# A fused encoder kernel: state-space products and sums moved between engines, cross-attention scores run seven pairs ahead

## The diff under test

The state-space stage: the products u x B are made by VectorE from PSUM instead of by GpSimd from a copy in SBUF that ScalarE made; B is broadcast anew for each unit. GpSimd adds the states in pairs and then in fours, and TensorE sums four tiles instead of ten. The next step sizes are made right behind the scans. Cross-attention: scores run seven slots ahead instead of five, in two pairs of banks instead of one; one shared bank serves the small uses that had three; keys and values each have three buffers and their own semaphores; the weights `wo4` and the keys lie where the copy of B was. The sums of the exponentials are turned, inverted as 112 x 16, and spread. GpSimd's units of the later layer start one quarter later.

```diff
-        b_s = sb("b_s", [P, 16, QT], pool=ssm)
+        kv_room = sb("kv_room", [P, 16, QT], pool=ssm)
...
-        wo4 = sb("wo4", [P, 4, D], pool=xat)
+        v_t = sb("v_t", [JR, 3, JC, 4 * P], pool=xat)
+        rs_s = sb("rs_s", [T, 16], pool=xat)
         e_t = sb("e_t", [P, 4, 2, JC * T], pool=xat)
         xd_end = XD[:, :, :].rearrange("p k n -> p (k n)")[:, 2048:2 * TOK]
-        nm_w = xd_end[:, 0:2 * P].rearrange("p (z n) -> p z n", z=2)
-        o_t = xd_end[:, 256:256 + 4 * T]
-        o_n = xd_end[:, 704:704 + 4 * T]
+        nm_w = xd_end[:, 0:4 * P].rearrange("p (z n) -> p z n", z=4)
...
-        k_s = enc_w0[:, 0:8 * S2].rearrange("p (z m n) -> p z m n", z=2, m=4)
-        v_t = enc_w0[:, 8 * S2:8 * S2 + 3072].rearrange("p (z j n) -> p z j n", z=2, j=JC)
+        k_s = enc_w0[:, 0:12 * S2].rearrange("p (z m n) -> p z m n", z=3, m=4)
+        wo4 = enc_w0[:, 12 * S2:12 * S2 + 4 * D].rearrange("p (k n) -> p k n", k=4)
 
...
-        RING = [("direct", (0, pair)) for pair in range(8)]
+        RING = [("b", (0, pair)) for pair in range(8)]
         for i in range(len(UNITS)):
-            RING += [("b", x) for x in copied_b(i)] + [("c", (i, pair)) for pair in range(8)]
+            RING += [("c", (i, pair)) for pair in range(8)]
+            if i + 1 < len(UNITS):
+                RING += [("b", (i + 1, pair)) for pair in range(8)]
         RING_AT = {u: n for n, u in enumerate(RING)}
...
 
                 n = RING_AT[(kind, at)]
                 if n >= 2:
-                    ring_wait(pe, *RING[n - 2])
+                    pe.wait_ge(bcast_used, n - 1)
                 i, pair = at
...
             def sum_states(i):
 
-                for pair in range(8):
-                    if pair < ADDED:
-                        pe.wait_ge(pair_added, i * ADDED + pair + 1)
-                    else:
-                        pe.wait_ge(bcast_used, 8 + 8 * i + pair + 1)
-                    if pair == 0 and i >= 1:
+                for four in range(4):
+                    pe.wait_ge(four_added, 4 * i + four + 1)
+                    if four == 0 and i >= 1:
                         pe.wait_ge(y_copied, i)
-                    for m in range(1 if pair < ADDED else 2):
-                        last = pe.matmul(ps[4][:, 0:QT], ident[:, :], st_h[:, i % 2, 2 * pair + m, :],
-                                         start=(pair == 0 and m == 0), stop=(pair == 7 and m == 1))
-                    last.then_inc(y_ready, 1)
+                    pe.matmul(ps[4][:, 0:QT], ident[:, :], st_h[:, i % 2, 4 * four, :],
+                              start=(four == 0), stop=(four == 3)).then_inc(y_ready, 1)
...
             for i, (c, q) in enumerate(UNITS):
-                if c == KC - 1 and q + 1 < NQ:
-                    pe.wait_ge(bc_split, q + 2)
-                for x in copied_b(i)[0:2]:
-                    broadcast("b", x)
+                uses = shared_uses(i)
+                first = [u for u in uses if u[0] in ("z", "bc")]
+                for kind, at in first:
+                    shared[kind](at)
                 if i >= 1:
                     sum_states(i - 1)
-                for kind, at in window_order(i):
-                    if kind == "b":
-                        broadcast("b", at)
-                    else:
-                        shared[kind](at)
+                for kind, at in uses[len(first):]:
+                    shared[kind](at)
...
                     broadcast("c", (i, pair))
+                if i + 1 < len(UNITS):
+                    pe.wait_ge(bc_split, UNITS[i + 1][1] + 1)
+                    for pair in range(8):
+                        broadcast("b", (i + 1, pair))
...
             def scan(i, half):
                 n = slice(HALF * half, HALF * (half + 1))
                 dve.wait_ge(dA_ready, 2 * i + half + 1)
-                if i == 0:
-                    dve.wait_ge(bcast_used, 4 * (half + 1))
-                else:
-                    dve.wait_ge(b_mult, 8 * (i - 1) + 4 * (half + 1))
+                dve.wait_ge(bcast_used, RING_AT[("b", (i, 4 * half + 3))] + 1)
                 h = st_h[:, i % 2, n, :].rearrange("p n k -> p (n k)")
                 dve.tensor_tensor_scan(h, dA[:, n, :, :].rearrange("p n b t -> p (n b t)"), h, 0.0,
                                        ALU.mult, ALU.add).then_inc(scan_done, 1)
+
+            def multiply_b(i, pair):
+                c, q = UNITS[i]
+                at = RING_AT[("b", (i, pair))]
+                if i >= 2:
+                    dve.wait_ge(y_ready, 4 * (i - 2) + pair // 2 + 1)
+                dve.wait_ge(bcast_ready, at + 1)
+                dve.tensor_tensor(st_h[:, i % 2, 2 * pair:2 * pair + 2, :], PS[:, 2 * (at % 2):2 * (at % 2) + 2, 0:QT],
+                                  u_f[:, c:c + 1, q * QT:(q + 1) * QT].to_broadcast([P, 2, QT]), ALU.mult)\
+                    .then_inc(bcast_used, 1)
...
                 scan(i, 0)
+                scan(i, 1)
                 if c == 0 and q + 1 < NQ:
                     split(q + 1)
-                scan(i, 1)
+                    step_sizes(2 * q + 2)
+                    step_sizes(2 * q + 3)
                 if late_uses(i):
                     dve.wait_ge(res_biased, q)
...
-                if c == 0 and q + 1 < NQ:
-                    step_sizes(2 * q + 2)
-                    step_sizes(2 * q + 3)
+                if i + 1 < len(UNITS):
+                    if i == 0:
+                        dve.wait_ge(u_done, 2)
+                    for pair in range(8):
+                        multiply_b(i + 1, pair)
...
             for i in range(len(UNITS)):
-                if i + 1 < len(UNITS):
-                    c, q = UNITS[i + 1]
-                    u2 = u_f[:, c:c + 1, q * QT:(q + 1) * QT].to_broadcast([P, 2, QT])
-                    pool.wait_ge(u_done, i + 2)
-                    for pair in range(8):
-                        pool.wait_ge(b_copied, 8 * q + pair + 1)
-                        if i >= 1:
-                            pool.wait_ge(y_ready, 8 * (i - 1) + pair + 1)
-                        pool.tensor_tensor(st_h[:, (i + 1) % 2, 2 * pair:2 * pair + 2, :],
-                                           b_s[:, 2 * pair:2 * pair + 2, :], u2, ALU.mult).then_inc(b_mult, 1)
                 if late_uses(i):
                     root_and_shift(UNITS[i][1] - 1)
-                for pair in range(ADDED):
+                for pair in range(8):
                     h0, h1 = st_h[:, i % 2, 2 * pair, :], st_h[:, i % 2, 2 * pair + 1, :]
-                    pool.wait_ge(bcast_used, 8 + 8 * i + pair + 1)
+                    pool.wait_ge(bcast_used, RING_AT[("c", (i, pair))] + 1)
                     pool.tensor_tensor(h0, h0, h1, ALU.add).then_inc(pair_added, 1)
+                    if pair % 2 == 1:
+                        h0, h1 = st_h[:, i % 2, 2 * pair - 2, :], st_h[:, i % 2, 2 * pair, :]
+                        pool.wait_ge(pair_added, 8 * i + pair + 1)
+                        pool.tensor_tensor(h0, h0, h1, ALU.add).then_inc(four_added, 1)
             root_and_shift(NQ - 1)
 
 
         kg_arg, kg_trig, kg_done, k_stored = (
...
-        PAIRS, AHEAD = B * 8, 5
-        kv_loaded, KV_0 = [z_ready, z_abs], len(UNITS)
+        PAIRS, AHEAD = B * 8, 7
+        k_loaded, K_0 = [z_ready, z_abs, bc_ready], (len(UNITS), len(UNITS), NQ)
+        v_loaded, V_0 = [bc_copied, bc_split, u_done], (NQ, NQ, len(UNITS))
...
         def xat_load(sp):
-            sp.wait_ge(b_mult, 8 * (len(UNITS) - 1))
             for i in range(2):
                 sp.wait_ge(kv_stored[i], 32 * (B // 2))
             for r in range(4):
                 sp.dma_start(k_s[32 * r + 16:32 * r + 32, :, :, :].rearrange("p z m n -> p (z m n)"),
-                             dr["ones"][0].partition_broadcast(16))\
-                    .then_inc(wo_loaded, 16)
-            for b in range(B):
-                if b >= 2:
-                    sp.wait_ge(st_ready, 8 * (b - 1))
+                             dr["ones"][0].partition_broadcast(16)).then_inc(wo_loaded, 16)
+
+            def load_keys(b):
                 heads = dr["k_all"][b].rearrange("(m r d) n -> r d m n", m=4, r=4)
                 for r in range(4):
-                    sp.dma_start(k_s[32 * r:32 * r + 16, b % 2, :, :], heads[r]).then_inc(kv_loaded[b % 2], 16)
-                if b >= 2:
-                    sp.wait_ge(av_done, 4 * (b - 1))
-                sp.dma_start(v_t[0:JR, b % 2, :, :].rearrange("p j n -> p (j n)"), dr["v_all"][b])\
-                    .then_inc(kv_loaded[b % 2], 16)
-                if b == 0:
-                    sp.wait_ge(y_copied, len(UNITS))
-                    sp.dma_start(wo4[:, :, :], dr["wo4"]).then_inc(wo_loaded, 16)
-                if b == 2:
-                    moe_load(sp)
+                    sp.dma_start(k_s[32 * r:32 * r + 16, b % 3, :, :], heads[r]).then_inc(k_loaded[b % 3], 16)
+
+            def load_values(b):
```

(151 more changed lines are left out.)

68 lines of the change are left out of this document (19 added, 49 removed).

## What the kernel has to compute

```python
def _L0_attn_ref(x, A_log, W_dt, b_dt, W_xp, b_xp, W_out, b_out):
    A = -jnp.exp(A_log)
    dt = jax.nn.softplus(x[:, :, 0:1] * W_dt[:, 0][None, None, :] + b_dt)
    BC = jnp.einsum('bld,ed->ble', x, W_xp) + b_xp
    Bm, Cm = (BC[..., :D_STATE], BC[..., D_STATE:])
    def step(state, inputs):
        dt_t, x_t, B_t, C_t = inputs
        state = exp(A * dt_t) * state + dt_t * x_t * B_t
        return (state, einsum('bdn,bn->bd', state, C_t))
    ...
def _L0_xattn_ref(x, context, Wq, bq, Wk, bk, Wv, bv, Wo, bo):
    q, k, v = (x @ Wq.T + bq), (context @ Wk.T + bk), (context @ Wv.T + bv)
    attn = softmax(einsum('bihd,bjhd->bhij', q, k) * SCALE)   # 16 heads of 16
    return einsum('bhij,bjhd->bihd', attn, v) @ Wo.T + bo
```

## Where the time went without the edit

| | before |
|---|---|
| time, median of 3 runs (lowest, highest) | 2744.46 us (2738.45, 2745.64) |
| profiled execution, its span | 2742.51 us, 2740.6 us |
| busy: PE, DVE, ACT, POOL | 2173.6, 1608.5, 734.0, 894.8 us |
| mean granted TensorE clock | 0.86 of full speed |
| the 16 scans (L682) in all | 183.8 us, from 29.3 us to some 8 us after 320.8 us |
| 90 to 150 us: DVE, POOL busy | 52.6 of 60 us, 40.0 of 60 us |
| 620 to 680 us: matmuls that read keys or values, granted clock | 538 (224 make one batch), 0.86 |
| 510 to 530 us: the same | 88, 0.64 |
| longest wait of VectorE for the layer-norm root of POOL, 390 to 800 us | 15.9 us |

### One profiled run, no edit

How to read it: one execution, slowest core, us unless ns; L and a number is a source line. 1 busy time by engine, 2 the same in 40 slices (tenths; PEclk the granted TensorE clock), 3 DMA queues, 4 the chain that set the end, 5 groups by cost and what they waited for, 6 DMA issues and landing times.

```text
span 2740.6 us, 36682 instructions
## 1 busy us (share of the span) xinstructions
PE 2173.6 (79%) x14852; PEld 1517.0 (55%) x14852; DVE 1608.5 (59%) x3034; ACT 734.0 (27%) x1387; POOL 894.8 (33%) x715
## 2 busy tenths in 40 slices
PE   7787777577669997899999999987666786767776
PEld 2333345455546665787888888776454553434532
DVE  7888835355542332455555565566399996455245
ACT  6545232223221122222222222222222221111122
POOL 7886349916300002343534434332200002110000
PEclk9888878788778998899999999998767657888987
DMA  4212233111110001000100100100331010400000
GB/s 135 80 47 85 76 61 105 35 52 46 41 38 30 1 1 73 1 1 1 60 1 1 60 1 1 45 1 1 90 68 34 26 30 24 95 0 0 1 0 27
DMA packets 63592, 101.22 MB, mean 37 GB/s; under 512 B 32361, under 2 KB 56930, under 8 KB 62210
## 3 DMA queue, kind: packets, MB, share of 16 engines
q1 hardware_dynamic: 63426, 98.90, 12.5%
HBM read 78.39 MB, written 20.50 MB: 36 GB/s over the span
## 4 chain that ended last, share of the span: by engine, by line
PE 58%; DVE 23%; POOL 7%; DMA 4%; ACT 4%; issue 3%; SPq 0%; POOLq 0%; DVEq 0%; ACTq 0%
PE PS L1422 8%; PE PS L1438 7%; PE PS L1178 4%; DVE st_h L682 4%; DVE top L2176 3%; PE PS L1157 3%; DVE w_s L2185 3%; PE PS L1339 3%; DMA enc_w<-v_all_scratch 3%; PE PS L884 2%; PE PS L2062 2%; DVE ln_st L265 2%; PE PS L2052 2%; PE PS L1367 2%; DVE XD L1039 2%
## 5 line engine op out<-in xcount | busy, mean ns | idle before, releaser
L284 POOL TENSOR_SCALAR ln_ve<-ln_mv 128x2 f32<-128x2 f32 (+1 forms) x91 | 20.2, 222 | 1491.4 <-DVE ln_mv L268 1491.2
L884 PE MATMUL PS<-enc_w,q_s 32*112 32x375 f32 x512 | 144.8, 604 | 120.3 <-DVE XD L1039 64.3
L1614 DVE TENSOR_TENSOR p_x<-PS,cols 128x1024 f32<-128x1024 f32 x112 | 129.3, 1217 | 147.6 <-PE PS L1384 147.6
L1676 POOL TENSOR_TENSOR q_x<-q_f,cols 128x2048 f32<-128x2048 f32 x56 | 208.7, 3746 | 9.7 <-ACT q_f L1534 9.7
L1039 DVE TENSOR_REDUCE XD<-PS 112x2 f32<-112x750 f32 x128 | 120.3, 940 | 140.0 <-PE PS L884 140.0
L682 DVE TENSOR_TENSOR_SCAN st_h<-dA,st_h 128x3584 f32<-128x3584 f32 x16 | 183.8, 11512 | 0.0
L1007 ACT ACTIVATE e_t<-PS 125x672 f32<-125x672 f32 x128 | 93.5, 730 | 287.0 <-PE PS L897 287.0
L774 POOL TENSOR_TENSOR st_h<-b_s,XD 128x896 f32<-128x896 f32 x56 | 166.3, 3005 | 8.1 <-PE PS L492 6.8
L884 PEld LDWEIGHTS PS<-enc_w,q_s 32*112 32x112 f32 x512 | 51.9, 200 | 162.7 <-DVE XD L1039 97.3
L1242 DVE SCALAR_TENSOR_TENSOR XA<-PS,gate_w,XA 112x256 f32<-112x256 f32 x128 | 61.9, 484 | 135.4 <-PE PS L1178 135.4
L1946 PE MATMUL PS<-dg,e_p 112*125 112x112 f32 x384 | 83.9, 415 | 66.1 <-ACT dg L2130 66.1
(11 more groups left out here) (351 smaller groups left out, 4905.5 us busy)
## 6 DMA issues: line engine op xcount, KB each, us to landing
v_all_scratch<-v_st SPq DMA_DIRECT2D x16, 750.0 KB
enc_w<-v_all_scratch SPq DMA_DIRECT2D x16, 750.0 KB
t_ring<-k_scratch SPq DMA_DIRECT2D x8, 784.0 KB, 12.2
enc_w<-in_enc_w SPq DMA_DIRECT2D x2, 3072.0 KB, 10.6
wc<-in_enc_w SPq DMA_DIRECT2D x2, 3072.0 KB, 10.7
k_all_scratch<-k_st SPq DMA_DIRECT2D x16, 375.0 KB
enc_w<-k_all_scratch SPq DMA_DIRECT2D x64, 93.8 KB
ctx_k<-in_ctx SPq DMA_DIRECT2D x16, 281.2 KB
```

Of the source, the lines that this page charges most:

```text
L884: ins = pe.matmul(ps[a][0:T, 0:S2], q_s[h, m, b * T:(b + 1) * T], k_s[h, b % 2, m, :], start=True, stop=True)
L1614: last = dve.tensor_tensor(p_x[:, m, :, :, :], ps[1][:, m * P:(m + 1) * P].rearrange("p (h i) -> p h i", i=16).unsqueeze(2) .to_broadcast( ...
L1676: last = pool.tensor_tensor(q_x[:, c, :, :].rearrange("p t (h i) -> p t h i", i=16), q_f[:, k % 2, c, :].rearrange("p (t i) -> p t i", i=1 ...
```

## Expected

VectorE was taken to bound the state-space stage, and waits, with no engine full, cross-attention. 2744 - 15 - 10 - 96 = 2623 us; predicted 2625 us, range 2575 to 2675.

## On the chip

New time over old: 0.9608, so faster.

The kernel takes 2635.09 us (median of 4 runs, 2629.68 to 2639.79) against 2742.63 us of the kernel before on the same chip (4 runs). The ratio is 0.9608, with a 95% interval of 0.9583 to 0.9633: 107.5 us less. The profiled execution, the slowest of the four, spans 2638.0 us, 102.6 us less than the profiled one of before (2740.6 us).

What follows compares the result with a forecast made beforehand.

Steps and rivals of the forecast that it cites:

- State-space stage, forecast 15 us: State-space stage, where VectorE decides: products moved from GpSimd to VectorE, with shorter windows on TensorE and ScalarE, take 15 us off.
- The trade: State-space stage: about 62 us lost in scans come back, 56 multiplies on VectorE add 60 us; alone even.
- GpSimd's adds: State-space stage: twelve adds per unit, about 14 us, fit under sixteen multiplies (17 us), so scans should run undisturbed.
- The 15 us on top: State-space stage: shorter windows on TensorE and ScalarE, whose waits show as VectorE gaps, give 15 us beyond the even exchange.
- Keys loaded before the stage ends: End of the state-space stage: the first keys load before it ends, 10 us less.
- Cross-attention, forecast 96 us: Cross-attention: reciprocal, value-load waits and half-clock stretches go; a batch falls from about 25 to 19 us, 16 x 6 us.
- the loop of shifted scores and exponential: Cross-attention: it stays because its banks are still single, at about 1.8 us a slot.
- The slower case: Whole kernel: GpSimd's adds still run into scans and the shared bank eats the cross-attention gain; about 2800 us, chance slower 0.04.
- The layer-norm root: Cross-attention: the root on GpSimd, for which VectorE waited 15.9 us once, comes earlier too.

## Afterwards

### Why the prediction was right, and where its terms were off

The main cause of the 107.5 us: cross-attention lost its waits, once a batch and once a slot. The 128 exponentials span 339.8 us instead of 411.7, and TensorE is without work for 17.0 us of that time instead of 116.5. The state-space stage gave another 24.8 us. VectorE's scans no longer stand behind GpSimd's products there, but the multiplies that VectorE took over cost nearly as much, so most of the 24.8 us are smaller gains around that trade.

The forecast was 121 us less in all, and 107.5 us came. The total is closer than its parts: one came out 10 us larger than forecast, one 9 us and one 24 us smaller, and the profiles show 4.6 us less in the later stages, which no term stood for.

**State-space stage, forecast 15 us, measured 24.8 us.** The trade came out as said: scans 62.8 us less (183.8 to 121.0), 56 multiplies 58.7 us more, so it gave 4.1 us. GpSimd's adds fitted under the multiplies; no scan was over 7.617 us. The 15 us on top, put down to shorter windows on TensorE and ScalarE, had no sum behind them. What showed in their place were VectorE's small operations, no longer beside GpSimd's products (0.61 instead of 1.21 us for one of them, about 7 us in all), and 12 us less waiting for the output projection, whose cause was not isolated. That GpSimd and VectorE hold each other up was also seen when a stream of GpSimd products that nobody needed was added: an add of 1.13 us then took 8.32 us, and the kernel was 73 us slower.

**Keys loaded before the stage ends, forecast 10 us, measured 1.3 us.** This step failed. The stretch between the stages was not waiting for keys: in the kernel before, the first scores started at 371.76 us, released by ScalarE's copy of the queries, and not by a load:

```profile
371.76 0.89 PE L884 MATMUL PS<-enc_w,q_s 32*112 32x375 f32 x4 [0.72 <-ACT q_s L992]
```

The projection, the queries and their copies fill that stretch in both kernels.

**Cross-attention, forecast 96 us (25 to 19 us a batch), measured 71.9 us (25.7 to 21.2).** The forecast had the waits end and the loop of shifted scores and exponential stay, at 1.8 us a slot. That mechanism held, the size of a batch didn't: the forecast 19 us were 14.4 us of loop (8 slots of 1.8) and 4.6 us for everything else; the measured 21.2 are 15.3 (8 slots of 1.91) and 5.9. The changed kernel's timeline, one batch at the higher clock (2.4 GHz); exponentials, the output projection, and one start of shifted scores (L871):

```profile
601.02 0.73 ACT L988 ACTIVATE e_t<-PS 125x672 f32<-125x672 f32 x1 [1.18 <-PE PS L871]
...
603.37 0.73 ACT L988 ACTIVATE e_t<-PS 125x672 f32<-125x672 f32 x1 [1.62 <-PE PS L871]
...
605.28 0.73 ACT L988 ACTIVATE e_t<-PS 125x672 f32<-125x672 f32 x1 [1.18 <-PE PS L871]
...
605.80 1.98 PE L919 MATMUL PS<-enc_w,XD 128*112 128x256 f32 x8
...
608.77 0.73 ACT L988 ACTIVATE e_t<-PS 125x672 f32<-125x672 f32 x1 [2.76 <-PE PS L871]
...
610.68 0.73 ACT L988 ACTIVATE e_t<-PS 125x672 f32<-125x672 f32 x1 [1.18 <-PE PS L871]
...
611.55 0.33 PE L871 MATMUL PS<-q_s,enc_w 32*125 32x112 f32 x1
...
612.59 0.73 ACT L988 ACTIVATE e_t<-PS 125x672 f32<-125x672 f32 x1 [0.71 <-PE PS L871]
...
618.86 0.73 ACT L988 ACTIVATE e_t<-PS 125x672 f32<-125x672 f32 x1 [1.18 <-PE PS L871]
```

An undisturbed slot takes 1.91 us (610.68 to 612.59; forecast 1.8, before 2.03). It is the loop: the exponential ends at 611.41 us and frees its banks, the shifted scores start at 611.55 and run for 0.92 us, and the next exponential starts at 612.59. In 68 of the 128 slots the shifted scores start within 0.16 us of the exponential's end. In the others TensorE's further work, which it takes in its order, comes between: the spread sums stretch one slot to 2.35 us (601.02 to 603.37), the turned sums one to 2.47 and the output projection one to 3.49 (605.28 to 608.77). Eight slots come to some 17.8 us at the higher clock (601.02 to 618.86). The rest, to 21.2, is new queries, turned residuals, the waits that are left and stretches at the lower clock of 1.2 GHz, and was not divided among them. So both terms were taken too small, the one for everything else more than the loop. The mean granted clock was 0.90, and 0.77 in the last 60 us. Before, TensorE was at the lower clock behind long waits: the granted clock was 0.64 from 510 to 530 us, behind 18.31 us without work.

```profile
516.75 0.96 PE L884 MATMUL PS<-enc_w,q_s 32*112 32x375 f32 x1 [18.31 <-DVE XD L1039]
```

The Trainium skill, "TensorE: Matmul & The Clock Gate", section "What's actually happening", says that the throttled state is the default and activity releases it. Cross-attention agrees in direction: fewer gaps, 0.90 instead of 0.83. The state-space stage went the other way: TensorE was busy 262.6 of 301 us instead of 260.0 of 327, and the mean granted clock was 0.76 instead of 0.83.

**Which part of it did the work.** Each part, undone alone in the changed kernel, costs much: values in two buffers with the scores waiting for them 101.0 us between first and last exponential, the wide reciprocal 55.1, GpSimd's former order 36.0, one pair of score banks 26.1. Their sum is 218 us, three times the 71.9 us that all of them give together. In the kernel before, stalls lay on top of one another: while VectorE was busy with the 2.96 us reciprocal (604.17 to 607.13 us), a value load issued at 601.96 was still under way and held the scores until 610.24. Part of the excess also comes from the change itself, whose one shared bank the wide reciprocal holds. So the prices of the parts undone can't be added. With the other parts in place and the value load coupled again, the stretch was even longer than before the change (440.6 against 411.7 us). What one part alone gives in the kernel before was not run. The scores' distance of seven slots gave nothing that can be measured: with five the kernel took 2632.4 us.

**The slower case**, about 2800 us if GpSimd's adds still ran into the scans and the one shared bank ate the gain of cross-attention, didn't come: no scan was stretched, and TensorE's waits for the shared bank came to 11.1 us in 8 waits, 7.3 of them by two sets of queries behind a turned maximum. The layer-norm root, for which VectorE had waited 15.95 us once, came in time as forecast: the longest wait for it was 1.6 us.

### What to carry to other kernels

When several waits come once in a round, don't add up what each of them is worth: here each of four parts, undone alone, costs 26 to 101 us, and all of them together gave 72 us. Let a consumer wait only for what it reads: scores that waited for values too, with two buffers for them instead of three, cost 101 us. When a stage is made faster, look at the side work that another engine must finish within it: GpSimd's units of a later layer, unmoved, would have grown a wait of 16 us into one of 37 us.

### What the runs showed of the hardware

Three VectorE scans of two SBUF operands that began beside a row of GpSimd tensor operations stood until the row was over (25.58, 26.78 and 27.45 us instead of 7.61). Others got in, and GpSimd stood instead: one in the kernel before, in 7.61 us, and all of them in a run whose GpSimd products each waited for the one before (7.6 to 9.5 us, with 8.32 us for an add of 1.13 us). What decides between the two is open. VectorE's multiplies of a PSUM operand with an SBUF operand weren't slowed by GpSimd's adds beside them: none of the 128 took over 1.092 us, with a median of 1.08 to 1.09 us. Scores that waited for a load of 750 KB went on 8.3 us after its issue in one kernel and 10.1 us in one with four smaller loads issued right behind it.
